# Moving the next group's low-part subtraction from the vector engine to pool, and shifting attention rounds

### What is the reference?

```python
x = x + 0.5 * ffn(layernorm(x), ...)
x = x + attn(layernorm(x), ...)
x = x + 0.5 * ffn(layernorm(x), ...)

def attn(inputs, ...):                        # 2048 tokens, 1024 channels
    x = conv(inputs, conv_w) + conv_b         # to 3 * 256 channels
    q, k, v = split(x, 3)                     # in blocks of 128 tokens
    qh = einsum('btd,dhe->bthe', q, wq) + bq  # 16 heads of 64; kh and vh alike
    ...
    scores = einsum('bqhe,bkhe->bhqk', qh * scale, kh)
    p = softmax(where(causal, scores, NEG_INF))
    o = einsum('bhqk,bkhe->bqhe', p, vh)
    o = einsum('bqhe,hed->bqd', o, wo) + bo
    return o @ proj_w + proj_b
```

### What was edited?

Pool makes the low parts instead of DVE, behind its normalisations of units 11 (chunks 0 and 1), 13 (2 and 3) and 15 (4 and 5). ACT makes the high parts in rounds 11, 11, 13, 13, 15 and 16 instead of 11 to 16. DVE's subtraction for the low part of the attention output (`a_oT_lo`) goes from rounds 7, 11, 15 and 19 to rounds 8, 12, 16 and 19. The first value product of the next group goes into round 19, ahead of the last product of probabilities and values.

```diff
@@ general(first, last)
     if not last:
         for n, part in enumerate((0, 2, 1, 3)):
             rounds[14 + n].append(("qk", 1, part))
-        after = [("v", 1, n) for n in range(2 * GT)] + after
+        rounds[ROUNDS - 1].append(("v", 1, 0))
+        after = [("v", 1, n) for n in range(1, 2 * GT)] + after
...
-SPLIT_ROUNDS = (11, 12, 13, 14, 15, 16)
+LOW_ROUNDS = (8, 12, 16, 19)
+SPLIT_ROUNDS = (11, 11, 13, 13, 15, 16)
@@ pool
+            def split_low(g, c):
+                pool.wait_ge(xs_hi, NCH * g + c + 1)
+                high, low = (x[:, c, :].rearrange("p (t s m) -> p t s m", t=GT, s=4) for x in xs)
+                pool.tensor_tensor(low, tokens(c), high.bitcast(F32), ALU.subtract).then_inc(xs_lo, 1)
@@ pool, body, in each unit u behind the normalisation
+                    for c in range(NCH):
+                        if not last and u == min(SPLIT_ROUNDS[c], UNITS - 1):
+                            split_low(g + 1, c)
@@ vector
-            def split_low(g, c):
-                dve.wait_ge(xs_hi, NCH * g + c + 1)
-                high, low = (x[:, c, :].rearrange("p (t s m) -> p t s m", t=GT, s=4) for x in xs)
-                dve.tensor_tensor(low, tokens(c), high.bitcast(F32), ALU.subtract).then_inc(xs_lo, 1)
@@ vector, body, in each round u
-                    for c in range(NCH):
-                        if not last and u == SPLIT_ROUNDS[c] + 1:
-                            split_low(g + 1, c)
...
-                    if u >= V_LAG + 3 and (u - V_LAG - 3) % 4 == 0:
-                        quad = (u - V_LAG - 3) // 4
+                    if u in LOW_ROUNDS:
+                        quad = LOW_ROUNDS.index(u)
                         for i in range(2):
                             c = 2 * quad + i
                             dve.wait_ge(o_hi, KH * g + c + 1)
```

### What does the profiler show before the change?

One profiled execution on the slowest core, in us unless ns is written; L12 is line 12 of the kernel. 1 busy time (PEld: TensorE's weight loads), 2 busy tenths in 40 slices (PEclk: granted clock), 3 DMA queues, 4 the chain that ended last, 5 costly groups with the idle time before them and its releaser, 6 DMA issues.

```text
span 1018.1 us, 15266 instructions
## 1 busy us (share of the span) xinstructions
PE 916.2 (90%) x4992; PEld 697.7 (69%) x4992; DVE 715.1 (70%) x1491; ACT 419.6 (41%) x1127; POOL 360.4 (35%) x305
## 2 busy tenths in 40 slices
PE   4788989898899999999988998998899798999997
PEld 2466667675433677788766786777677576887885
DVE  5677777679998898655586488189458857667552
ACT  3533333221134326243675356256435544433331
POOL 2144444546653221000233133133133432554565
PEclk9999999999999999999999999999999999999999
DMA  9432332333224341684003032212153485333432
GB/s 289 157 125 88 122 117 89 116 112 105 92 94 132 131 146 68 227 290 173 14 11 93 2 83 85 62 41 72 52 136 84 143 256 159 125 125 146 133 115 104
DMA packets 43012, 119.97 MB, mean 118 GB/s; under 512 B 7232, under 2 KB 16448, under 8 KB 41536
## 3 DMA queue, kind: packets, MB, share of 16 engines
q1 hardware_dynamic: 42944, 119.11, 35.8%
HBM read 87.64 MB, written 31.46 MB: 117 GB/s over the span
## 4 chain that ended last, share of the span: by engine, by line
PE 61%; DVE 21%; issue 7%; ACT 6%; DMA 3%; POOL 2%; SPq 0%; POOLq 0%; DVEq 0%; ACTq 0%
PE a_p_g L1846 17%; PE a_p_g L634 11%; PE f_p_m L634 6%; PE c_p_m L1292 4%; PE c_p_m L1294 3%; PE c_p_m L1296 3%; PE c_p_m L1295 3%; PE a_p_s L1870 2%; PE a_p_o L1894 2%; ACT a_s L1642 2%; DVE a_sums L1746 2%; PE a_p_s L577 1%; DVE f_nst L399 1%; DVE a_s L1743 1%; DVE a_pt L1760 1%
## 5 line engine op out<-in xcount | busy, mean ns | idle before, releaser
L1575 POOL TENSOR_TENSOR a_s<-a_s,a_sums 128x512 f32<-128x512 f32 x64 | 66.6, 1040 | 279.6 <-DVE a_sums L1752 279.6
L280 POOL TENSOR_TENSOR f_y<-f_y,f_res 128x512 f32<-128x512 f32 x64 | 84.3, 1317 | 143.7 <-DVE f_y L492 143.0
L1642 ACT ACTIVATE a_s<-a_s,a_nmx 128x128 f32<-128x128 f32 x256 | 99.3, 390 | 41.1 <-DVE a_nmx L1748 41.1
L634 PE MATMUL f_p_m<-f_wsign,f_a_hi 128*128 128x512 f32 x256 | 106.4, 416 | 0.0
L1846 PE MATMUL a_p_g<-c_xs_hi,x_room 128*128 128x512 f32 x256 | 94.6, 417 | 10.1 <-DVE c_xs_lo L1708 9.5
L634 PE MATMUL f_p_m<-f_wsign,f_a_lo 128*128 128x512 f32 x256 | 102.5, 400 | 0.0
L634 PE MATMUL a_p_g<-f_wsign,f_a_hi 128*128 128x512 f32 x256 | 102.5, 400 | 0.0
L634 PE MATMUL a_p_g<-f_wsign,f_a_lo 128*128 128x512 f32 x256 | 100.4, 392 | 0.0
L277 POOL TENSOR_TENSOR f_res<-f_res,f_hbias 128x512 f32<-128x512 f32 x64 | 84.2, 1316 | 8.7 <-DMA f_res<-x_after_attention 6.2
L1292 PE MATMUL c_p_m<-c_vf,c_ring_f 128*128 128x512 f32 (+1 forms) x192 | 73.9, 542 | 7.0 <-DVE c_ring_f L964 6.9
L1294 PE MATMUL c_p_m<-c_vh,c_ring 128*128 128x512 f32 x192 | 75.4, 393 | 5.2 <-issue 2.9
(11 more groups left out here) (222 smaller groups left out, 2200.8 us busy)
## 6 DMA issues: line engine op xcount, KB each, us to landing
c_raw<-in_conv_w_dram SPq DMA_DIRECT2D x24, 768.0 KB, 4.3
f_w_raw<-in_w_t_dram SPq DMA_DIRECT2D x8, 1024.0 KB, 11.0
f_res<-in_x_dram SPq DMA_DIRECT2D x16, 512.0 KB, 4.3
x_after_ffn<-f_y SPq DMA_DIRECT2D x8, 1024.0 KB, 6.4
f_xin<-x_after_attention SPq DMA_DIRECT2D x8, 1024.0 KB, 5.0
f_res<-x_after_attention SPq DMA_DIRECT2D x16, 512.0 KB, 4.3
out_dram<-f_y SPq DMA_DIRECT2D x8, 1024.0 KB, 6.3
f_xin<-in_x_dram SPq DMA_DIRECT2D x7, 1024.0 KB, 5.0
```

The lines of the kernel that those rows point to most:

```text
L280: pool.tensor_tensor(y[:, p, t, h], y[:, p, t, h], res[:, t, h], ALU.add).then_inc(y_done, 1)
L634: last = pe.matmul(p_m[:, q % 2, :], part[p][:, k, q // 2 * P:q // 2 * P + P], wsign[:, k, q % 2 * HALF:q % 2 * HALF + HALF], start=(k == ...
L1575: pool.tensor_tensor(s[:, r], s[:, r], sums[:, r].unsqueeze(2).broadcast_to([P, 4, P]), ALU.mult).then_inc(probs_ready, 1)
L1642: done = act.activation(s[:, r, h, :], s[:, r, h, :], ACT.Exp, bias=nmx[:, r, h:h + 1], scale=SCALE, accum_out=sums[:, r, h:h + 1])
```

### How long did it take before?

| | |
|---|---|
| Time, median of 3 runs | 1018.08 us (1016.97 to 1020.89) |
| Profiled execution, own time | 1019.92 us |
| Profiled execution, span | 1018.1 us |
| Mean granted TensorE clock | 0.989 |
| PE busy | 916.2 us (90%) |
| DVE busy | 715.1 us (70%) |
| ACT busy | 419.6 us (41%) |
| POOL busy | 360.4 us (35%) |
| Chain that ended last | PE 61%, DVE 21%, issue 7%, ACT 6%, DMA 3%, POOL 2% |

### Faster or slower?

The kernel now needs 1.2% less time.

The changed kernel takes 1007.49 us (median of 4 runs, 1006.02 to 1010.62) against 1019.49 us for the kernel before beside it. The ratio is 0.9879, with a 95% interval of 0.985 to 0.9909: 1.2% or 12.0 us faster. The profiled execution is the slowest of the four (1010.62 us); it has a span of 1008.8 us and a mean granted TensorE clock of 0.978, where the other three have 0.984 to 0.988.

The account below looks back on a forecast made before the run. Rounds at group turns bound by chains through the vector engine, not TensorE; 2.0 + 1.4 + 0.3 = 3.7 us per turn, 11 us for three; pool's hold-up costs 2: 1018 - 11 + 2 = 1009 us, range 1003 to 1016.5.

Parts of the forecast that it names:

- relieves the vector engine of 4.1 us per turn: Rounds between token groups: six subtractions of 0.68 us move to pool, about 1.3 us each there; shorter vector rounds save 0.3.
- 2.0 us per turn for the waits: Between token groups: TensorE's waits for low parts fall by this much per turn, as low parts and loads start earlier.
- The later subtraction for the attention output counts as nothing: In the rounds between token groups: moving the subtraction for the attention output later was counted as nothing.
- TensorE's waits for low parts shrink from 3.2 to 1.2 us per turn: Between token groups: waits of 9.5 us over three turns, 3.2 us each, shrink to about 1.2 us.
- the 1.5 to 2.5 us forecast: At the turn to the next group: its first key and query products start about 1.5 to 2.5 us sooner.
- 3.7 - 0.7 = 3.0: Per turn between groups: gains of 3.7 us, less 0.7 us because pool work holds up the vector engine.
- The value product fills a wait: At each turn: the next group's first value product fills TensorE's 1.61 us wait for copied probabilities, saving 1.4 us.
- Pool work holds up the vector engine: In the turns: vector instructions slow beside pool work, costing 0.7 us per turn, 2 us in all.
- The way to 1025 us: At the turns: pool's subtractions before its next normalisation delay softmax, 3 x 3 x 2 = 18 us; chance of slower 0.08.

### Why the time was as predicted, and which steps were not

The measured time, 1007.49 us, lies close to the 1009 us that was predicted, but two of the steps behind that sum were wrong, and the match is in part luck: two effects of opposite sign that it left out nearly cancel.

**The main cause is that TensorE is idle for less time where one group of 512 tokens gives way to the next, 12.4 instead of 22.9 us in these three turns, and what brings it is pool's pairs together with the later output subtraction.** Pool makes the low parts of the next group's input two at a time, behind the normalisations of units 11, 13 and 15 (a unit is four heads on one block of tokens, and a new one enters the pipeline in each round), and the vector engine makes the attention output's low part one round later. The parts, taken off one at a time:

- With pool making the low parts one behind each normalisation and all else as in the change, the kernel took 1024.58 us, 0.5% slower than before (ratio 1.0049), and TensorE was idle for 24.4 us. With the pairs kept and only the scalar engine's high parts put back to one per round, it kept the gain, 1008.48 us (0.9891). So the pairs are needed and the early high parts are not.
- With the output's subtraction alone put back, it took 1020.23 us, ratio 1.0, and TensorE was idle for 22.3 us. This run has the early high parts; whether the later place is needed as much without them is not shown.
- With the low parts made by the vector engine in the new order, it took 1016.80 us, ratio 0.9956: two thirds of the gain are pool's, but only in this order.
- With the first value product put back behind the rounds, it took 1014.44 us, ratio 0.9922, so the rest brings about two thirds of the gain without it.

**Pool, idle for most of these rounds, makes the low parts and relieves the vector engine of 4.1 us per turn, so that they start earlier and the rounds are shorter: wrong as a gain of its own.** Pool making the low parts with nothing else changed gave 1018.79 us, ratio 0.9986, no measurable difference. Pool works in order. One low part per round stands behind the next unit's normalisation, and that waits for a sum from the vector engine's next round: in the kernel before with pool making them one by one and the later subtraction, pool stood idle for 1.84 us with the second chunk's high part already made. With pool alone TensorE waits as long for pool (3.6 us in the second turn) as it did for the vector engine (3.5 us), and most of the vector engine's freed time becomes waiting. The prediction followed the rounds of the changed kernel with its pairs, and so its 2.0 us per turn for the waits came out near, but it gave them to pool as such and not to the pairs.

**The later subtraction for the attention output counts as nothing: wrong, and by the whole gain.** Put back alone, it returned the time to that of the kernel before. In its old round the vector engine stands behind the scalar engine's high part (25.9 us in 12 places; 9.8 us in 3 in the changed kernel, 15.2 us in 12 in the kernel before) just ahead of the mask whose round releases pool's normalisation and, behind it, the low parts. Moved alone in the kernel before it gave nothing either (1020.97 us, 1.0012). The prediction judged it by itself; its worth lies in what stands behind it in the vector engine's stream, once pool depends on that. With it put back TensorE waits 13.3 us in the three turns for the copied probabilities, in the changed kernel not at all.

**TensorE's waits for low parts shrink from 3.2 to 1.2 us per turn: right in kind, a little small.** They went from 9.5 to 1.8 us over the three turns, 2.6 us per turn, and in the second turn the first query product of the next group starts 2.0 us and the first key product 2.9 us sooner after the turn's start, against the 1.5 to 2.5 us forecast. Here is the luck: the prediction had 1.4 us per turn for the value product against a wait for copied probabilities, but those waits went from 10.4 us to none, 3.5 us per turn; and it did not name the new waits for the attention output's low part, 7.7 us in seven places, 2.6 us per turn. Beyond the 1.4 us the two nearly cancel. In all TensorE's idle time fell by 3.5 us per turn and the turns became 3.0 us shorter in the profiled execution, where the prediction had 3.7 - 0.7 = 3.0.

**The value product fills a wait, 1.4 us per turn: right in the trace, not settled by the times.** Without it TensorE is idle for 16.2 instead of 12.4 us in the three turns, 1.3 us per turn. Of this the wait for copied probabilities that it fills is 0.8 us per turn, not the 1.61 us of the kernel before, since the rest of the change shortens that wait; the rest is spread over the waits for both kinds of low part. With it put back the ratio is 0.9922 (0.9889 to 0.9955) against 0.9879 (0.985 to 0.9909), and the intervals overlap.

**Pool work holds up the vector engine, 0.7 us per turn: right in kind, too large.** The tiny instruction by which this was read (`a_nmx`, 128x4) took 12.0 us in 48 places of the kernel before and 13.2 us in the changed one, 485 to 740 us: 0.4 us per turn. In the kernel with the output's subtraction put back, a tiny instruction of the vector engine took 1.06 us beside pool's subtractions, where it takes 0.17 us elsewhere. In the changed kernel the longest case beside a subtraction is 0.78 us in the first turn and 0.34 us in the second. The Trainium skill, "GPSIMD Engine Reference", section 1, Specifications, says that pool shares its SBUF interfaces with the vector engine, so that instructions with two SBUF inputs or in a two-port mode can be held up; the 1.06 us beside pool's subtractions agrees. Pool's price of one subtraction, estimated at 1.3 us from its adds, was 1.27 us.

**The way to 1025 us, pool's subtractions ahead of its next normalisation delaying the softmax by 2 us per pair, did not come about.** In five of the six places where a normalisation stands behind a pair, pool waits for the vector engine once more after the pair, for 0.18 to 1.08 us, so the pair had not held it up there; in the sixth, in the third turn, it goes on at once.

**The gain is uneven, 4.40, 0.74 and 3.94 us in the three turns of the profiled execution, and the second turn shows why.** TensorE stood for 1.98 us for the output's low part and was then granted half its clock for a while. Stretches of 2 us of the changed kernel (busy time of PE, PEld, DVE, ACT, POOL, then the granted clock, DMA share and GB/s):

```profile
627.00:629.00 2.00, 0.27 (x5) 0.30 (x7) 2.00 (x4) 0.85 (x2) 2.00 (x3) 1.00 0.00 0
629.00:631.00 2.00, 2.00 (x21) 1.67 (x18) 0.84 (x2) 0.00 (x0) 0.45 (x1) 0.59 0.49 130
631.00:633.00 2.00, 2.00 (x7) 1.54 (x6) 0.69 (x1) 0.00 (x0) 0.00 (x0) 0.56 1.01 257
633.00:635.00 2.00, 2.00 (x21) 1.45 (x20) 0.00 (x0) 0.51 (x2) 0.00 (x0) 1.00 0.97 225
```

Busy for 4 us at 0.59 and 0.56 of full speed, it lost (0.41 + 0.44) x 2 = 1.7 us, an estimate. In the kernel with the high parts not early, whose second turn has no such stretch, the wait is 0.80 us and the turn gains 3.5 us instead of 0.74. The longer wait and the clock make 1.2 + 1.7 = 2.9 us, about the 2.75 us between these two turns. No run changed that wait alone.

### What carries over to other kernels?

When work moves to an engine that runs in order, ask behind what it will stand there: an idle engine is of no use to a subtraction that has to wait for the next instruction's releaser, and two pieces behind one release can be worth more than one behind each. Judge the parts of such a change together, and take them off one at a time afterwards: here two parts that gave nothing measurable alone, or with each other, were each needed for the whole 1.2%. When two traces are compared, count TensorE's idle time and what its clock cost apart: two falls of the clock in one profiled execution, 3.4 us, hid most of the 3.8 us that the value product was worth.

### What did the runs show of the hardware?

TensorE's granted clock fell from full to half (2.4 to 1.2 GHz) behind single waits of 2 us and less: 1.98 us in the changed kernel, shown above, and 1.85 us in the last group of the kernel before. There the stretches of 2 us after 760 us read:

```profile
760.00:762.00 2.00, 0.96 (x7) 0.59 (x5) 1.90 (x9) 0.37 (x2) 0.00 (x0) 1.00 0.00 0
762.00:764.00 2.00, 1.19 (x14) 1.23 (x16) 1.90 (x4) 1.65 (x8) 1.04 (x1) 0.81 0.02 4
764.00:766.00 2.00, 2.00 (x10) 1.49 (x8) 1.38 (x3) 0.00 (x0) 0.00 (x0) 0.50 0.87 225
766.00:768.00 2.00, 2.00 (x11) 1.65 (x10) 0.65 (x3) 0.85 (x2) 1.60 (x3) 0.83 0.25 59
```

The length of the wait alone does not tell them apart: the wait of 1.80 us at 630.65 us in the kernel before was followed by no fall, one of 1.67 us in the kernel before with pool one by one and the later subtraction was, by 0.63 and 0.51 in the next two stretches of 2 us. In the 2.00 us ahead of the fall in the kernel before TensorE was busy for 0.96 us. A fall cost an estimated 1.5 to 1.7 us in most turns, up to 2.7 us. The Trainium skill, "TensorE: Matmul & The Clock Gate", Part 1, says that the array is given half the pulses of its clock after it has been too little busy; the drop to 0.50 agrees with that.

Pool's subtraction of 128x512 with two inputs took 1.27 us, the vector engine's 0.68 us, a ratio of 1.9. The Trainium skill, "GPSIMD Engine Reference", section 3.1, gives 1.96 for a two-input add four times as long, which agrees.
